# The softmax shift is turned by VectorE in 32x32 blocks, and the local core zeroes exponentials instead of masking scores

**Profiler page.** The page is one execution under the profiler, slowest core; times in us unless marked ns, Lnnn a source line. Parts: engine busy times, 40 slices in busy tenths (PEclk is TensorE's granted clock), DMA queues, the critical chain, the costliest instruction groups (busy, mean ns, idle before and its releaser), DMA issues.

```text
span 1062.8 us, 17140 instructions
## 1 busy us (share of the span) xinstructions
PE 899.3 (85%) x6749; PEld 484.9 (46%) x6749; DVE 697.9 (66%) x1272; ACT 523.2 (49%) x1017; POOL 166.5 (16%) x217
## 2 busy tenths in 40 slices
PE   1898998899467899999999899476889999999888
PEld 0485665566333333333334467363333333333457
DVE  7975544455877677777776346858676777777353
ACT  1441444445132466666666554131366666666742
POOL 9500000001240011111111100022011111111120
PEclk9888999999675899999999989676699999999989
DMA  6330322320023211111010000006120111110001
GB/s 169 103 67 30 97 53 64 68 47 2 0 93 76 81 45 47 46 28 43 24 46 2 1 1 2 0 1 169 44 82 25 39 31 46 46 46 2 1 1 41
DMA packets 49696, 47.95 MB, mean 45 GB/s; under 512 B 8744, under 2 KB 43216, under 8 KB 49488
## 3 DMA queue, kind: packets, MB, share of 16 engines
q1 hardware_dynamic: 47744, 46.30, 16.7%
q10 hardware_dynamic: 1872, 0.55, 0.3%
HBM read 32.80 MB, written 13.63 MB: 44 GB/s over the span
## 4 chain that ended last, share of the span: by engine, by line
PE 69%; DVE 20%; DMA 3%; ACT 3%; issue 3%; SPq 1%; POOL 1%; DVEq 0%; ACTq 0%
PE pv_bank L475 15%; PE max_bank L412 15%; PE score_bank L453 14%; DVE neg_max L1071 7%; PE max_bank L416 5%; PE max_bank L655 3%; PE score_bank L663 2%; PE score_bank L457 2%; PE max_bank L511 2%; DMA k_rows<-qk_parts 2%; ACT probs L784 2%; DVE normed L1013 1%; DVE stats L989 1%; PE score_bank L519 1%; DMA q_rows<-neg_max_rows 1%
## 5 line engine op out<-in xcount | busy, mean ns | idle before, releaser
L1071 DVE TENSOR_REDUCE neg_max<-max_bank 128x4 f32<-128x1024 f32 (+7 forms) x416 | 425.3, 1047 | 201.5 <-PE max_bank L416 200.0
L784 ACT ACTIVATE probs<-score_bank 128x512 f32<-128x512 f32 (+2 forms) x784 | 393.1, 556 | 294.0 <-PE score_bank L453 181.5
L412 PE MATMUL max_bank<-k_rows,q_rows 96*128 96x256 bf16 (+3 forms) x1024 | 267.0, 329 | 28.1 <-DVE neg_max L1071 15.9
L453 PE MATMUL score_bank<-q_rows,k_rows 98*128 98x512 bf16 (+3 forms) x1056 | 267.3, 316 | 12.3 <-ACT probs L784 6.8
L475 PE MATMUL pv_bank<-probs,v_all 128*9 128x512 f32 (+3 forms) x2112 | 202.3, 455 | 2.7 <-POOL probs L1423 2.3
L453 PEld LDWEIGHTS score_bank<-q_rows,k_rows 98*128 98x128 bf16 x1056 | 93.2, 99 | 171.2 <-ACT probs L784 91.2
L1423 POOL TENSOR_SCALAR_AFFINE_SELECT probs<-probs 128x512 f32<-128x512 f32 x128 | 81.2, 634 | 485.1 <-ACT probs L784 484.8
L412 PEld LDWEIGHTS max_bank<-k_rows,q_rows 96*128 96x128 bf16 x1024 | 97.9, 101 | 107.2 <-DVE neg_max L1071 50.3
L416 PE MATMUL max_bank<-causal_n,ident_b 128*128 128x128 bf16 x512 | 112.0, 232 | 0.0
L416 PEld LDWEIGHTS max_bank<-causal_n,ident_b 128*128 128x128 bf16 x512 | 53.0, 103 | 39.0 <-issue 6.8
L457 PE MATMUL score_bank<-local_t,ident_b 128*128 128x256 bf16 (+1 forms) x288 | 62.0, 259 | 0.0
(11 more groups left out here) (258 smaller groups left out, 849.6 us busy)
## 6 DMA issues: line engine op xcount, KB each, us to landing
q_rows<-qk_parts SPq DMA_DIRECT2D x144, 96.0 KB
k_rows<-qk_parts SPq DMA_DIRECT2D x144, 96.0 KB
qk_parts<-qk_split SPq DMA_DIRECT2D x48, 256.0 KB, 3.5
b_qkv_w<-L_attn_b_w_qkv SPq DMA_DIRECT2D x1, 1536.0 KB, 10.2
x<-L_attn_a_x SPq DMA_DIRECT2D x2, 512.0 KB, 5.9
out<-x SPq DMA_DIRECT2D x4, 256.0 KB, 2.3
q_rows<-neg_max_rows SPq DMA_DIRECT2D x48, 8.0 KB
b_out_w<-L_attn_b_w_out SPq DMA_DIRECT2D x1, 512.0 KB, 11.6
```

The costliest lines, as they stand in the source:

```text
L412: mm = nc.tensor.matmul(bank[:, at + k:at + k + w], QA[par][0:MROW, qb // HQ, j, qb % HQ * P:(qb % HQ + 1) * P], KA[par][0:MROW, j, k0 + k ...
L453: mm = nc.tensor.matmul(bank[:, at:at + nq], KA[par][:, j, kb * P:(kb + 1) * P], QA[par][:, c, j, q0 - c * CH:q0 - c * CH + nq], start=u = ...
L784: nc.scalar.activation(PR[:, half + heads[0]:half + heads[0] + nh, 0:nq], st[n % ST_RING][:, 0:nh * nq].rearrange("p (h q) -> p h q", h=nh ...
L1071: v.tensor_reduce(nmax[:, heads[0]:heads[0] + nh, qb], src[:, :, 0:nk], AX.X, ALU.max, negate=True).then_inc(s.mfree, 1)
```

**Timings so far.**

- median of 3 runs: 1066.71 us (1063.7 to 1070.56)
- the profiled execution: its time, its span: 1064.52 us, 1062.8 us
- TensorE products, busy: 899.3 us (85%)
- VectorE busy: 697.9 us (66%)
- ScalarE busy: 523.2 us (49%)
- GpSimd busy: 166.5 us (16%)
- the chain that ended last, TensorE, VectorE: 69%, 20%
- local core, 124 to 144 us: TensorE, VectorE, ScalarE, GpSimd busy: 18.45, 10.40, 9.69, 0.00 of 20 us
- causal core, 450 to 550 us: the same: 92.76, 73.44, 65.40, 16.91 of 100 us
- granted TensorE clock in these two stretches: 1.00, 1.00

**Task.**

```python
def attention(q, k, v, allowed):          # 16 heads, head size 8
    scores = einsum('bhqd,bhkd->bhqk', q, k) * 8 ** -0.5
    attn = softmax(where(allowed, scores, NEG))
    return einsum('bhqk,bhkd->bhqd', attn, v)

# local core (a):    allowed = (dist > 0) & (dist <= 128) & (key >= 0) and dist = query - key
# causal cores (f0, f1): allowed = key <= query
```

**Modification.** VectorE turns the split shift itself with `transpose`, in 32x32 blocks of a 128x32 operand. The result lies in four blocks of 32 partitions, so a half's shift goes to the query operand in four DMAs in place of one. The turning product, its slots in the bank ring and the copy out of PSUM are gone. The order of the DMAs on the queue is changed in the local core. In the local core the mask products of the score tiles are gone; GpSimd zeroes the exponentials out of range, with one or two `affine_select` per step. The max tile of the first query block has a mask of its own, in which the first query keeps key 0.

```diff
-        nmax2 = sb("neg_max_parts", [P, 2, P // (G * HQ), G, HQ], BF16)
-        nrow = [sb(f"neg_max_rows{i}", [2 * G * HQ, P], BF16) for i in range(2)]
+        nmax2 = sb("neg_max_parts", [P, 2, 2, G, HQ], BF16)
+        nrow = [sb(f"neg_max_rows{i}", [P, 2 * G * HQ], BF16) for i in range(2)]
...
-    plan.cleared = [] if local else [k for k, s in enumerate(steps) if s[6] is not None]
+    plan.cleared = [k for k, s in enumerate(steps) if s[6] is not None]
-    plan.alone = first_at + (1 if local else 3)
+    plan.alone = plan.second + (1 if local else 4)
...
-            def max_rows(half, group):
-                base = group * nm
-                slot = plan.slot["ab"[half]]
-                pe.wait_ge(s.nmax[half], group * 2 + 2)
-                pe.wait_ge(s.mfree, base + slot + 1)
-                rows = mx[slot % MAX_RING][:, :].bitcast(BF16)
-                nc.tensor.transpose(rows[:, 0:P], nmax2[:, half, :, :, :].rearrange("p a j q -> p (a j q)"),
-                                    idb[:, :]).then_inc(s.mfull, 1)
...
                 if k in (0, plan.chunk) and m == 0:
-                    pe.wait_ge(s.rows[k > 0], (group + 1) * 16)
+                    pe.wait_ge(s.rows[k > 0], (group + 1) * QUADS * 16)
...
-                    if mask is not None:
-                        mm = nc.tensor.matmul(bank[:, at:at + mask[1]], idb[:, :],
-                                              mask_t[:, mask[0]:mask[0] + mask[1]], start=False, stop=True,
-                                              skip_group_check=True)
...
+                            dve.wait_ge(s.nmax[half], group * 2 + 2)
+                            if group:
+                                dve.wait_ge(s.rows[half], group * QUADS * 16)
+                            v.transpose(nrow[half][:, :], nmax2[:, half, :, :, :].rearrange("p a j q -> p (a j q)")
+                                        ).then_inc(s.turned[half], 1)
...
-                sp.wait_ge(s.mfree, group * plan.nm + plan.slot["ab"[half]] + 1 + MAX_RING)
-                sp.dma_start(QA[par][MROW:ROWS, half, :, :].rearrange("r j (q t) -> r (j q) t", t=P),
-                             nrow[half][:, :]).then_inc(s.rows[half], 16)
+                sp.wait_ge(s.turned[half], group + 1)
+                for u in range(QUADS):
+                    dst = QA[par][MROW:ROWS, half, :, :].rearrange("r j (q u t) -> r u (j q) t", u=QUADS, t=P // QUADS)
+                    sp.dma_start(dst[:, u, :, :],
+                                 nrow[half][u * 32:(u + 1) * 32, :]).then_inc(s.rows[half], 16)
...
                 load(par, 0, b, h0)
+                if plan.local:
+                    rows(1 - par, 0, group - 1)
                 sp.wait_ge(s.sfull, (group - 1) * plan.nt)
                 load(par, 1, b, h0)
                 rows(1 - par, 1, group - 1)
-                rows(par, 0, group)
+                if not plan.local:
+                    rows(par, 0, group)
...
+                    first, width = plan.steps[k][6]
+                    if first < P:
+                        own = block[:, :, 0:P]
+                        if plan.steps[k][1] == 0:
+                            last = nc.gpsimd.affine_select(out=own, in_=own, compare_op=ALU.is_ge, fill=0.0, base=0,
+                                                           pattern=[[0, G], [P - 1, P]], channel_multiplier=-P)
+                        else:
+                            last = nc.gpsimd.affine_select(out=own, in_=own, compare_op=ALU.is_ge, fill=0.0, base=-1,
+                                                           pattern=[[0, G], [1, P]], channel_multiplier=-1)
+                    if first + width > P:
+                        after = block[:, :, P - first:2 * P - first]
+                        last = nc.gpsimd.affine_select(out=after, in_=after, compare_op=ALU.is_ge, fill=0.0, base=-1,
+                                                       pattern=[[0, G], [1 - P, P]], channel_multiplier=P)
+                    last.then_inc(s.clear, 1)
...
+            pool_core(pool, sa, PLAN_A)
```

More of the change, by code:

```diff
@@ L52 @@
 MAX_RING, ST_RING = 2, 3
+QUADS = P // 32
 class Plan:
@@ L109, in core_plan @@
     plan.second = min(n for n, m in enumerate(maxes) if m[0] >= TPB // 2)
[L110 to L113, removed]
-    plan.cleared = [] if local else [k for k, s in enumerate(steps) if s[6] is not None]
-    plan.slot = {e: n for n, e in enumerate(plan.ring)}
+    plan.ns, plan.nt, plan.nm = len(steps), nt, len(maxes)
+    plan.cleared = [k for k, s in enumerate(steps) if s[6] is not None]
     LAG = 0.11
-    first_at = len(plan.ring[:plan.slot["a"] + 1])
-    plan.alone = first_at + (1 if local else 3)
+    plan.alone = plan.second + (1 if local else 4)
     plan.chunk = sum(s[0] == 0 for s in steps)
@@ L122, in core_plan @@
     c0 = sum(cols[:plan.chunk - 1]) / sum(cols)
-    weight = [0 if e == "a" or e == "b" else maxes[e][3] * len(maxes[e][1]) for e in plan.ring]
+    weight = [m[3] * len(m[1]) for m in maxes]
     def begin(g):
@@ L136, in core_plan @@
         total, done = sum(weight[at:]), 0
-        for e, w in zip(plan.ring[at:], weight[at:]):
+        for e, w in enumerate(weight[at:], at):
             t = begin(g) + (end(g) - begin(g)) * done / total
@@ L217, in program @@
         caus_n = sb("causal_n", [P, P], BF16)
-        caus_t = sb("causal_t", [P, P], BF16)
         loc_n = sb("local_n", [P, 2 * P], BF16)
-        loc_t = sb("local_t", [P, 2 * P], BF16)
+        first_n = sb("local_first_n", [P, P], BF16)
         lat_m = sb("latent_mask", [P, TPB, NLAT])
@@ L360, in stage_sems @@
                 s.nmax, s.rows = [sem(f"{name}_neg_max{i}") for i in range(2)], [sem(f"{name}_neg_max_rows{i}_stored") for i in range(2)]
+                s.turned = [sem(f"{name}_neg_max_turned{i}") for i in range(2)]
                 s.sfull = sem(name + "_score_bank_full")
@@ L397, in pe_core @@
             nm, nt, ns = plan.nm, plan.nt, plan.ns
-            mask_n, mask_t = (loc_n, loc_t) if plan.local else (caus_n, caus_t)
+            mask_n = loc_n if plan.local else caus_n
             def max_tile(group, n):
@@ L403, in max_tile @@
                 qb, heads, k0, nk = plan.maxes[n]
-                slot = plan.slot[n]
-                bank = mx[slot % MAX_RING]
-                pe.wait_ge(s.mfree, base + slot + 1)
+                bank = mx[(base + n) % MAX_RING]
+                pe.wait_ge(s.mfree, base + n + 1)
                 stride = 1024 // len(heads)
@@ L416, in max_tile @@
                     mm = nc.tensor.matmul(bank[:, at + nk - m:at + nk], idb[:, :],
-                                          mask_n[:, mask_n.shape[1] - m:], start=False, stop=True,
+                                          first_n[:, :] if plan.local and qb == 0 else mask_n[:, mask_n.shape[1] - m:],
+                                          start=False, stop=True,
                                           skip_group_check=True)
                 mm.then_inc(s.mfull, 1)
-            def max_rows(half, group):
-                base = group * nm
-                slot = plan.slot["ab"[half]]
-                pe.wait_ge(s.nmax[half], group * 2 + 2)
-                pe.wait_ge(s.mfree, base + slot + 1)
-                rows = mx[slot % MAX_RING][:, :].bitcast(BF16)
-                nc.tensor.transpose(rows[:, 0:P], nmax2[:, half, :, :, :].rearrange("p a j q -> p (a j q)"),
-                                    idb[:, :]).then_inc(s.mfull, 1)
             def ring_event(group, e):
-                if e in ("a", "b"):
-                    max_rows("ab".index(e), group)
-                    return
                 if e in (0, plan.second):
@@ L442, in score_tile @@
                 par, base = group % 2, group * nt
-                c, kb, q0, nq, _, _, mask = plan.steps[k]
-                if k in plan.cleared:
-                    mask = None
+                c, kb, q0, nq, _, _, _ = plan.steps[k]
                 n = sum(len(t) for t in plan.tiles[:k]) + m
                 if k in (0, plan.chunk) and m == 0:
-                    pe.wait_ge(s.rows[k > 0], (group + 1) * 16)
+                    pe.wait_ge(s.rows[k > 0], (group + 1) * QUADS * 16)
                 bank = st[n % ST_RING]
@@ L453, in score_tile @@
                     mm = nc.tensor.matmul(bank[:, at:at + nq], KA[par][:, j, kb * P:(kb + 1) * P],
-                                          QA[par][:, c, j, q0 - c * CH:q0 - c * CH + nq], start=u == 0, stop=mask is None,
+                                          QA[par][:, c, j, q0 - c * CH:q0 - c * CH + nq], start=u == 0, stop=True,
                                           skip_group_check=True)
-                    if mask is not None:
-                        mm = nc.tensor.matmul(bank[:, at:at + mask[1]], idb[:, :],
-                                              mask_t[:, mask[0]:mask[0] + mask[1]], start=False, stop=True,
-                                              skip_group_check=True)
                 mm.then_inc(s.sfull, 1)
@@ L479, in pe_core @@
```

(36 more changed lines are left out.)

**Predicted.** TensorE was taken to bound all three attention cores. Local masks 15 us, local turning waits and late DMA 4, causal turning 13 sum to about 32 us less: 1034 us, between 1017 and 1052.

**Outcome.** The kernel now needs 3.1% less time.

The changed kernel takes 1032.78 us (median of 4 runs, 1032.68 to 1039.31), the kernel before 1066.91 us (4 runs, 1063.7 to 1070.56): a ratio of 0.969, 95% interval 0.965 to 0.974. The profiled execution took 1032.68 us, with a span of 1031.0 us.

A forecast was written before the change was run, and what follows sets the result against it.

The forecast's parts named there:

- The local masks: Local core: mask products leave TensorE, GpSimd's waits take part back; 0.2 us left in each of 72 steps, some 15 us.
- The products: Local core: 288 mask products, 192 wide at 0.11 us and 96 narrow at about half, cost TensorE some 27 us.
- The loop: Local core, full step: scores, exponentials, two selects, values about 3.0 us, plus 1.45 us, over two steps: 2.2 us a step.
- The turning in the causal cores: Causal cores: some 20 us of TensorE idle before turning products; about 13 stay won, the rest returns as waits for VectorE's reductions.
- The turning in the local core: Local core: about 4 us won from turning waits and the shift's late DMA.
- Four DMAs in place of one: Shift's way to the query operand: about 2 us longer, mostly hidden because the shift is ready sooner.
- The strongest way to a slower kernel: Exponential, select, values chain takes 0.35 us more per full step, 17 us over 48, nothing won in causal cores: 1084 us.

**Why the prediction was right in its sum and wrong in its parts.**

The main cause of the 34 us is that TensorE no longer takes part in turning the shift. With the turning by VectorE alone, the kernel took 1028.8 us; with the zeroing by GpSimd alone, 1070.6 us, no better than before (1066.9 us).

**The sum.** The prediction was 1034 us (1017 to 1052), measured 1032.8 us. That it came so close was luck, as two errors cancelled: 15 us for the masks that were not there, and 17 us for the turning (4 in the local core, 13 in the causal ones) that turned out to be 38.

**The local masks: this step failed.** The prediction took 27 us of mask products off TensorE, saw most of it taken back by a loop of scores, exponentials, two selects and values of 2.2 us a step, and kept 0.2 us in each of 72 steps, 15 us. Adding the zeroing to a kernel that had the turning moved the median from 1028.8 to 1032.8 us. The intervals of these two overlap a little; by stage, the local core became 1.0 us shorter and the gap to the first causal core 4.1 us longer. Three things were missed or mis-sized:

- The products were priced well: a middle group took 15.70 us with neither masks nor zeroing and 18.85 us with the masks, 3.15 us, and the whole local core 144.8 and 167.2 us, 22.4 us, forecast 27. The loop was read well, too: 2.91 us from scores to values in the changed kernel, forecast 3.0, and 4.4 us for two steps (2.10 and 2.27 us), forecast 2.2 us each. What failed is what it was set against. The 2.44 us between values hold for some steps alone. With the masks on TensorE and the turning on VectorE, the nine intervals of a group were 1.80, 2.44, 2.01, 2.02, 1.33, 2.23, 2.44, 2.01 and 2.44 us, 2.08 us on the mean. With the zeroing they were 2.14, 1.98, 2.38, 1.78, 1.34, 2.05, 2.10, 2.27 and 1.99 us, 2.00 us on the mean: the long ones shrank, and three of the others grew to what the loop allows. That left 0.08 us a step, and not 0.2; 0.82 us a group on the mean of six, not 1.8.
- The last group has no max tiles of a next group to fill the waits. It went from 14.65 us with the masks to 17.80 us with the zeroing. The prediction treated all 72 steps alike.
- In GpSimd's queue its gate product of the first sequence stands behind the last zeroing, which ends at 255.2 us; there it now starts, and VectorE waits 8.3 us for it. The gap to the first causal core went from 60.2 to 64.3 us. With the last group alone masked on TensorE again, the last group took 14.65 us again, the gap 61.0 us, and the kernel took 1024.7 us.

**The turning in the causal cores: right in mechanism, too small in size.** The prediction counted 20 us of idle time before turning products and expected 13 to stay won, the rest coming back as waits for VectorE's reductions. Measured were 24.8 us, 12.4 in each core. The waits for the reductions did not grow but shrank, from 15.9 to 6.3 us in the whole kernel. What did come back is a wait for the shift's DMAs at the start of a core. The first group of the first causal core went from 60.25 to 62.40 us (that of the second from 58.62 to 60.90), the six middle groups from 31.49 to 29.22 us each, and the last one from 27.95 to 26.99 us. Putting TensorE's wait for the split back, without product, slot and copy, cost 6.9 and 8.5 us in the two causal cores, 18 us in the whole kernel. The other half of the 38 us was not taken apart by a run; the traces show two parts of it, the waits for a bank of the two-bank ring right after the turning product, and an earlier shift.

**The turning in the local core: forecast 4 us, measured 12.3.** A middle group went from 21.45 to 18.85 us with the turning by VectorE alone. The 21.45 us hold one group of 23.70 us, in which the granted clock was 0.66 for 5 us; the other five are 21.00 us on the mean. The wait for the split is worth 0.84 us where it was put back (18.03 us without it, 18.87 with it), beside GpSimd's zeroing and TensorE's waits for it; its share of the 2.6 us is not shown. The prediction did not see TensorE's waits for key rows, 5.7 us in 117 us before the change. They came from loads standing in the DMA queue behind the shift, and vanish with an earlier shift; with the turning by VectorE alone and the queue's old order put back, 0.9 us of this wait returned and the kernel stood at 1031.3 us, against 1028.8 with the new order; the intervals overlap.

**Four DMAs in place of one: the "mostly hidden" failed at the start of each core.** The prediction had the shift's way about 2 us longer and mostly hidden. The length was right; hidden it was in the middle of a core, and not at its start, where nothing runs ahead. TensorE's waits for these DMAs went from 5.4 to 20.5 us in the whole kernel: from 2.5 to 7.3 us at the start of the local core, and to 6.2 us at the start of each causal one. The first shift before the change and after it:

```profile
92.60 0.79 SPq L1357 DMA_DIRECT2D q_rows<-neg_max_rows  x1
...
94.78 0.40 PE L453 MATMUL score_bank<-q_rows,k_rows 98*128 98x256 bf16 x1 [1.20 <-DMA q_rows<-neg_max_rows]
```

```profile
96.80 0.21 DVE L1053 STREAM_TRANSPOSE neg_max_rows<-neg_max_parts 128x32 bf16<-128x32 bf16 x1
...
97.03 16.48 SPq L1333 DMA_DIRECT2D q_rows<-neg_max_rows  x8
...
100.96 1.03 PE L434 MATMUL score_bank<-q_rows,k_rows 98*128 98x256 bf16 x4 [4.55 <-DMA q_rows<-neg_max_rows]
```

From the first issue to the scores are 3.9 us, 2.2 us before the change. The queue took 0.61 us for one issue (median of 192), so the fourth starts some 1.8 us behind the first by this estimate, which is close to the difference. In the local core the time from VectorE's first memset to the result of the first group grew from 35.6 to 40.2 us; the lower clock (0.75 against 0.91 in the first 36 us) explains little of it, as the zeroing alone took 35.2 us at a clock of 0.80, and the turning alone 39.4 us at 0.84. The Trainium skill, in "VectorE: DVE Perf Modes", section "The three transpose paths", says that VectorE turns only within 32x32 blocks. By that, a 128x32 operand comes out as four blocks of 32 partitions, and the kernel is written for this: the trace has 0.21 us for the instruction, and four transfers behind it. No run here turned the shift in another shape. No run here had a single transfer of the turned shift, so its price over the whole kernel stays open.

**The strongest way to a slower kernel** was a loop 0.35 us longer than the step before the change, and nothing won in the causal cores, 1084 us. Neither came about, but its first half pointed at the right place: three of the nine intervals of a group grew by 0.26 to 0.37 us, and the zeroing alone gave 1070.6 us.

**What to carry to other kernels.**

A small product that waits for another engine costs more than its own time: here 11 us of turning products were worth 38 us, as the in-order TensorE stood before each, and each took a slot in a two-bank ring and made the next transfer late. But the new way has a price of its own where nothing hides it: here it was four small transfers in a row at the start of each core. When two parts of a change act on the same stage, price each against the stage as the other one leaves it, and time each alone. Take the length of a step from the mean over a whole group, as one interval between two steps can be the longest of them. And when work moves to an idle engine, look at the last round, where nothing fills the wait, and at what stands behind the work in that engine's queue.

**What the runs showed of the hardware.**

VectorE's small operations on the shift became longer where they ran beside GpSimd's selects. In the local core of the changed kernel:

```profile
148.40 0.29 DVE L1046 CAST neg_max_parts<-neg_max 128x16 bf16<-128x16 f32 x1
148.61 0.64 POOL L1420 TENSOR_SCALAR_AFFINE_SELECT probs<-probs 128x512 f32<-128x512 f32 x1
148.72 0.55 DVE L1048 TENSOR_TENSOR neg_max_parts<-neg_max,neg_max_parts 128x16 bf16<-128x16 f32 x1
```

Alone they take 0.17 us each (96.38 and 96.59 us of the same trace). From 100 to 250 us, the tensor_tensor took 0.55 us each of the eight times that a select was already running, and 0.17 or 0.18 us all other times; with the turning alone, where GpSimd does not zero there, it never took more than 0.18 us. The tensor_tensor ended at 149.27 us, just after the select at 149.25, while the maxima read from PSUM beside the selects stayed at 1.23 us. The Trainium skill, in "SBUF — State Buffer", section "Who interferes with whom", says that a VectorE instruction with two SBUF inputs contends with a GpSimd instruction that reads SBUF, and that the later one is blocked for the whole of the other. By that the trace agrees; both together cost 0.5 us per group here, as only one of a group's two halves meets a select, and on an engine that is not the bottleneck.

A second thing was the granted clock in the middle of a busy core: with the zeroing alone, two microseconds in which TensorE was busy for 0.64 us were followed, 2 us later, by some 3 us at or near half the clock, and this came back in the next group (0.59 and 0.56 from 220 to 224 us). The kernel before has it once: 2.45 of 5 us busy from 160 us on, then a mean clock of 0.66 for 5 us. With the turning alone, without such idle time, the clock was 1.00 for 117 us.
